# The order of the last attentions: both halves of attention 0, then both halves of attention 1

## The edit

`GROUPS` is put in the order attention, half, group. So every pass is followed by one for the other half, and the context is fetched three times after the first instead of once; the events of these pieces get the pass's number. The normalised rows of every pass but the first are made during an earlier pass and kept. Only the very first group's query projection is done input by input; the first ones of the other three passes now go output tile by output tile, with the scores of each put behind it, as in all other groups.

```diff
-GROUPS = [(hf, att, g) for hf in range(NH) for att in (0, 1) for g in range(NG)]
+GROUPS = [(hf, att, g) for att in (0, 1) for hf in range(NH) for g in range(NG)]
+PASSES = [(hf, att) for att in (0, 1) for hf in range(NH)]
...
-KEPT_NORMS = {(0, 1, NG - 1): ("X", 1, 0), (1, 0, 1): ("M", 0)}
-KEPT_UNTIL = {(0, 1, NG - 1): ("X", 1, 0), (1, 1, NG - 1): ("M", 0)}
+KEPT_NORMS = {(0, 0, NG - 1): ("X", 1, 0), (1, 0, 1): ("X", 0, 1), (0, 1, 1): ("X", 1, 1), (1, 1, 1): ("M", 0)}
+KEPT_UNTIL = {(0, 0, NG - 1): ("X", 1, 0), (1, 0, NG - 1): ("X", 0, 1), (0, 1, NG - 1): ("X", 1, 1), (1, 1, NG - 1): ("M", 0)}
...
     def q_projection(group):
         tag = ("X", *group, "q")
         use(tag)
-        if group[2] == 0:
+        if group == GROUPS[0]:
             do("linear_by_input", tag)
             done(tag)
         for co in range(CT):
-            if group[2]:
+            if group != GROUPS[0]:
                 do("linear", tag, co)
...
-        context = [("ctx_next", hf + 1, n) for n in range(HB * CT)] if after and after[0] != hf else []
+        context = [("ctx_next", PASSES.index((hf, att)) + 1, n) for n in range(HB * CT)] if after and after[0] != hf else []
...
-            if after[0] == hf and after[1] != att:
-                items(first[:2])
-                linear(("X", *group, "o"))
-                norm = items(first[2:], late_norm(("X", hf, 1)))
-                items(values(after, 1), norm)
-            elif after in KEPT_NORMS:
+            if after in KEPT_NORMS:
                 items(first[:2])
                 norm = items(first[2:], late_norm(KEPT_NORMS[after]))
                 linear(("X", *group, "o"))
...
-            def ctx_next(hf, n):
+            def ctx_next(to, n):
                 if n < 0:
-                    next_piece(hf, 0)
-                    next_piece(hf, 1)
+                    if to > 1:
+                        q.wait_ge(*HI.at("next", to - 1, HB * CT - 1))
+                        q.wait_ge(*LO.at("next", to - 1, HB * CT - 1))
+                    next_piece(to, 0)
+                    next_piece(to, 1)
                 elif n + 2 < HB * CT:
-                    q.wait_ge(*HI.at("next", n))
-                    q.wait_ge(*LO.at("next", n))
-                    next_piece(hf, n + 2)
+                    q.wait_ge(*HI.at("next", to, n))
+                    q.wait_ge(*LO.at("next", to, n))
+                    next_piece(to, n + 2)
```

More of the change, by code:

```diff
@@ L626, in make_plan @@
         after = GROUPS[i + 1] if i + 1 < len(GROUPS) else None
-        context = [("ctx_next", hf + 1, n) for n in range(HB * CT)] if after and after[0] != hf else []
+        context = [("ctx_next", PASSES.index((hf, att)) + 1, n) for n in range(HB * CT)] if after and after[0] != hf else []
         if context:
-            do("ctx_next", hf + 1, -1)
+            do("ctx_next", context[0][1], -1)
         items(keys(group, 1, 2), [("split_rows", KEPT_UNTIL[group], ct) for ct in range(CT)] if group in KEPT_UNTIL else [])
@@ L946, in banks_of @@
             if kind == "X":
-                return [0, 1, 2, 7] if name == "q" and tag[3] == 0 else [0, 1, 2]
+                return [0, 1, 2, 7] if name == "q" and tag[1:4] == GROUPS[0] else [0, 1, 2]
             return [0, 1, 2] if name == "in" else [5, 6, 7]
@@ L1246, in value @@
                 weights_ready(blk)
-                ctx_ready(group[0], bb)
+                ctx_ready(group, bb)
                 claim(bank, (KV_LO, (group, "v", bb, c)))
@@ L1254, in value, with ctx_ready @@
                 m.then_inc(*TILE.mark(group, "v", bb, c))
-            def ctx_ready(hf, bb):
-                key = ("ctx", bb) if hf == 0 else ("next", bb * CT + CT - 1)
+            def ctx_ready(group, bb):
+                n = PASSES.index(group[0:2])
+                key = ("next", n, bb * CT + CT - 1) if n else ("ctx", bb)
                 q.wait_ge(*LO.at(*key))
@@ L1573, in ctx_next @@
                 bb, ct = divmod(n, CT)
-                q.wait_ge(*CTX3[n % 2].at(n))
-                q.wait_ge(*TILE.at((hf - 1, 1, NG - 1), "k", bb, HG - 1))
-                e.activation(ctx_pair[0][:, bb, ct, :], ctx_raw[:, n % 2, :], ACT.Copy).then_inc(*HI.mark("next", n))
+                q.wait_ge(*CTX3[n % 2].at(to, n))
+                q.wait_ge(*TILE.at((*PASSES[to - 1], NG - 1), "k", bb, HG - 1))
+                e.activation(ctx_pair[0][:, bb, ct, :], ctx_raw[:, n % 2, :], ACT.Copy).then_inc(*HI.mark("next", to, n))
             def bias_rows(i):
@@ L1878, in split_ctx, with ctx_next @@
                 minus(e, ctx_pair[1][:, bb, :, :], stages[bb], ctx_pair[0][:, bb, :, :]).then_inc(*LO.mark("ctx", bb))
-            def ctx_next(hf, n):
+            def ctx_next(to, n):
                 if n >= 0:
                     bb, ct = divmod(n, CT)
-                    q.wait_ge(*HI.at("next", n))
-                    minus(e, ctx_pair[1][:, bb, ct, :], ctx_raw[:, n % 2, :], ctx_pair[0][:, bb, ct, :]).then_inc(*LO.mark("next", n))
+                    q.wait_ge(*HI.at("next", to, n))
+                    minus(e, ctx_pair[1][:, bb, ct, :], ctx_raw[:, n % 2, :], ctx_pair[0][:, bb, ct, :]).then_inc(*LO.mark("next", to, n))
             def bias_rows(i):
@@ L2094, in move_row, with next_piece, ctx_next @@
                                 row_pair[:, part, :].bitcast(F32)).then_inc(*VROW[p].mark(i, part))
-            def next_piece(hf, n):
+            def next_piece(to, n):
                 bb, ct = divmod(n, CT)
-                e.dma_start(ctx_raw[:, n % 2, :], ctxT[hf * HB + bb, :, ct, :]).then_inc(*CTX3[n % 2].mark(n))
-            def ctx_next(hf, n):
+                e.dma_start(ctx_raw[:, n % 2, :], ctxT[PASSES[to][0] * HB + bb, :, ct, :]).then_inc(*CTX3[n % 2].mark(to, n))
+            def ctx_next(to, n):
                 if n < 0:
-                    next_piece(hf, 0)
-                    next_piece(hf, 1)
+                    if to > 1:
[3 more added lines that the diff above has]
+                    next_piece(to, 1)
                 elif n + 2 < HB * CT:
-                    q.wait_ge(*HI.at("next", n))
-                    q.wait_ge(*LO.at("next", n))
-                    next_piece(hf, n + 2)
+                    q.wait_ge(*HI.at("next", to, n))
+                    q.wait_ge(*LO.at("next", to, n))
+                    next_piece(to, n + 2)
             def linear(tag, co):
```

## The program it belongs to

```python
def _forward(x, xf_1, xf_2, ...):
    res = x
    h = _layer_norm(x, ln1_scale, ln1_offset)
    x = res + _cross_attention(h, xf_1, wq1, bq1, wk1, bk1, wv1, bv1, wo1, bo1, bias_k1, bias_v1)
    res = x
    h = _layer_norm(x, ln2_scale, ln2_offset)
    x = res + _cross_attention(h, xf_2, wq2, bq2, wk2, bk2, wv2, bv2, wo2, bo2, bias_k2, bias_v2)
    h = _layer_norm(x, ln_mlp_scale, ln_mlp_offset)
    h = jax.nn.gelu(h @ w_fc1 + b_fc1, approximate=False) @ w_fc2 + b_fc2
    return x + h
```

## Where the time went without the edit

| | |
|---|---|
| time, median of 3 (lowest, highest) | 3149.02 us (3144.25, 3151.54) |
| the profiled execution's own time; its span | 3145.03 us; 3143.1 us |
| TensorE busy | 2914.5 us, 93% of the span |
| VectorE busy | 1736.7 us, 55% |
| ScalarE busy | 1202.7 us, 38% |
| GpSimd busy | 752.1 us, 24% |
| share of TensorE in the chain that ended last | 76% |
| bytes read from HBM | 141.90 MB, 46 GB/s over the span with the 1.84 MB written |

### Its profile

The page is one execution under the profiler, slowest core; times in us unless marked ns, Lnnn a source line. Parts: engine busy times, 40 slices in busy tenths (PEclk is TensorE's granted clock), DMA queues, the critical chain, the costliest instruction groups (busy, mean ns, idle before and its releaser), DMA issues.

```text
span 3143.1 us, 36977 instructions
## 1 busy us (share of the span) xinstructions
PE 2914.5 (93%) x14360; PEld 2234.6 (71%) x14360; DVE 1736.7 (55%) x3416; ACT 1202.7 (38%) x2704; POOL 752.1 (24%) x364
## 2 busy tenths in 40 slices
PE   8988998998997899999899999899999999999899
PEld 4533443443443688888798888788888788888788
DVE  1138868488894455555465456465464555464542
ACT  1132322222233344444454345444453444453442
POOL 0026646365563111111111211111111111111010
PEclk9988899998998899999999999999999999999999
DMA  4311011020112000101100111110110101101110
GB/s 190 153 55 38 27 52 41 27 81 3 39 55 105 14 28 28 54 28 34 48 28 27 41 41 47 60 41 28 41 41 28 41 27 42 37 32 41 41 42 36
DMA packets 28476, 146.23 MB, mean 47 GB/s; under 512 B 5184, under 2 KB 10304, under 8 KB 13840
## 3 DMA queue, kind: packets, MB, share of 16 engines
q1 hardware_dynamic: 28304, 143.88, 13.1%
HBM read 141.90 MB, written 1.84 MB: 46 GB/s over the span
## 4 chain that ended last, share of the span: by engine, by line
PE 76%; DVE 13%; ACT 7%; issue 3%; POOL 1%; DMA 0%; SPq 0%; ACTq 0%; DVEq 0%; POOLq 0%
PE ps L1044 17%; PE ps L1138 13%; PE ps L1251 5%; PE ps L1253 5%; PE ps L1252 5%; PE ps L1270 4%; PE ps L1268 4%; PE ps L1269 4%; PE ps L1305 3%; DVE scratch L1921 3%; ACT w_hi L1347 2%; PE ps L1178 2%; PE ps L1292 2%; PE ps L1218 2%; PE ps L1207 2%
## 5 line engine op out<-in xcount | busy, mean ns | idle before, releaser
L955 POOL TENSOR_TENSOR w_lo<-raw,w_hi 128x2048 fp32r<-128x2048 f32 (+1 forms) x72 | 313.1, 4348 | 1758.6 <-ACT w_hi L1347 1758.6
L1268 PE MATMUL ps<-ctx_hi,w_hi 128*128 128x376 f32 x1024 | 349.6, 341 | 3.3 <-DVE q_lo L1688 2.6
L1269 PE MATMUL ps<-ctx_lo,w_hi 128*128 128x376 f32 x1024 | 344.9, 337 | 0.0
L1270 PE MATMUL ps<-ctx_hi,w_lo 128*128 128x376 f32 x1024 | 344.2, 336 | 0.0
L1251 PE MATMUL ps<-w_hi,ctx_hi 128*128 128x512 f32 (+1 forms) x768 | 308.1, 401 | 9.1 <-DVE ctx_lo L955 5.5
L1988 POOL TENSOR_TENSOR buf<-buf,r 128x896 f32<-128x896 f32 x128 | 270.4, 2114 | 179.5 <-DVE buf L1836 152.3
L1252 PE MATMUL ps<-w_lo,ctx_hi 128*128 128x512 f32 (+1 forms) x768 | 304.1, 396 | 0.0
L1253 PE MATMUL ps<-w_hi,ctx_lo 128*128 128x512 f32 (+1 forms) x768 | 303.2, 395 | 0.0
L1628 ACT ACTIVATE scratch<-ps,soft 112x376 f32<-112x376 f32 x256 | 147.1, 574 | 405.0 <-DVE soft L1917 404.7
L1836 DVE TENSOR_TENSOR_SCAN buf<-w,ps 128x448 f32<-128x448 f32 x256 | 268.8, 1073 | 9.3 <-PE ps L1218 4.0
L1305 PE MATMUL ps<-pt,v_hi 128*128 128x224 f32 (+1 forms) x768 | 217.6, 318 | 49.6 <-DVE pt L955 49.6
(11 more groups left out here) (279 smaller groups left out, 6072.1 us busy)
## 6 DMA issues: line engine op xcount, KB each, us to landing
raw<-weights SPq DMA_DIRECT2D x72, 1024.0 KB, 4.8
plain<-weights SPq DMA_DIRECT2D x40, 1024.0 KB, 4.8
ctx_raw<-ctxT SPq DMA_DIRECT2D x16, 188.0 KB, 2.5
r<-ctxT SPq DMA_DIRECT2D x3, 752.0 KB, 7.8
k<-ctxT SPq DMA_DIRECT2D x3, 752.0 KB, 10.5
w<-ctxT SPq DMA_DIRECT2D x3, 752.0 KB, 13.2
v<-ctxT SPq DMA_DIRECT2D x3, 752.0 KB, 15.7
x<-xT SPq DMA_DIRECT2D x2, 896.0 KB, 13.9
```

The costliest lines, as they stand in the source:

```text
L955: return e.tensor_tensor(dst, src, hi.bitcast(F32), ALU.subtract)
L1268: e.matmul(ps[:, bank, 0:SP], hi, ctx_pair[0][:, bb, ct, :], start=ct == 0, stop=False)
L1269: e.matmul(ps[:, bank, 0:SP], hi, ctx_pair[1][:, bb, ct, :], start=False, stop=False)
L1270: m = e.matmul(ps[:, bank, 0:SP], lo, ctx_pair[0][:, bb, ct, :], start=False, stop=ct == CT - 1)
```

## Expected

TensorE, busy 93% of the span, was taken as the bound, with little but its gaps to win. Removing 41 us and adding 11 us left 30 us of gain: 3149 - 30 = 3119 us, 8 times in 10 between 3108 and 3134 us.

## Timing with the edit

The edit saved 0.60% of the run time.

The changed kernel takes 3129.66 us (median of 4, 3128.29 to 3133.02), the kernel before in the same comparison 3148.78 us. The ratio is 0.9940, with a 95% interval from 0.9928 to 0.9953: 19 us less, with 15 to 23 us in the interval. The profiled execution took 3133.02 us, its span is 3131.2 us.

A forecast was written before the change was run, and what follows sets the result against it.

The forecast's parts named there:

- the two waits that should vanish: TensorE's late-stage waits at pass starts: 18.9 us for the first probabilities, mostly removed, and 9.6 us for normalised rows, removed.
- 18.9 us for the first probabilities: Late stage, pass starts: three TensorE waits before the probabilities' transposes; projections in four parts between scores remove most.
- 9.6 us for the norm: Pass starts: two TensorE waits for normalised rows of the attention just finished; removed, as rows come from a pass further back.
- 11 us of lost clock: Behind five long TensorE gaps the granted clock falls; 2.2 us taken for each, 11 us in all, counted as removed.
- The small waits that parts and moved norms leave: Small waits kept by interleaved projections and the two moved norms; 4 us taken back from the gain.
- The added reloads: Two more context reloads beside a pass's last group, 16 pieces each on ScalarE and VectorE: 3.3 us more, 7 us for two.
- ScalarE and VectorE have room: Beside a pass's last group, both engines were said to have room for the added reloads' copies and subtractions.
- The reason for the long first wait: Pass starts, 18.9 us in three waits: first query projection done whole, four heads' scores following with nothing between.
- The rival that did not come: Reloads in the weights' load queue delay weights or first keys some 20 us at two boundaries; about 3160 us; slower: 0.03.

## Review

### Why the prediction was right, and where it was off

**The main cause.** The first query projections of passes two to four now go in four parts between scores, and that is the whole gain. With this part of the change alone, in the old order of passes, the kernel took 3128.14 us; with the order alone 3151.21 us; with both 3127.59 us; with neither 3152.02 us, all in one comparison. The direction, the time (3129.66 us inside 3108 to 3134 us) and the two waits that should vanish were forecast rightly; the size was put at 30 us and is 19 us, 24 us when measured again.

**What was removed: right.** The forecast counted 30.1 us of TensorE's waits at the starts of passes (18.9 us for the first probabilities, 9.6 us for the norm, 1.6 us) and 11 us of lost clock behind them. All of those waits are gone in the trace after, the granted clock at the starts is 1.00 where it was 0.66, and the lost clock was some 10 us.

**The small waits that parts and moved norms leave: mis-sized.** The forecast took back 4 us for them; they are about 11.5 us, and this is the term that makes the forecast gain too large. With projections in parts alone, the waits for the turned probabilities rose from 48.3 to 54.4 us and a small row by 0.6 us, 6.7 us together: each pass start now has waits (0.7 and 1.2 us) behind its first weighings. With the new order and the moved norms as well, but without the two added reloads, the same row stood at 56.1 us, and the linear products waited 2.3 us more for the values' low part and 0.8 us more for the keys': 4.8 us more. Which of the moved norms and the new neighbours of the passes these come from, no run parts.

**The added reloads: about right.** The forecast read 3.3 us for one from the reload that the kernel had, and put two at 7 us. With the two left out (passes three and four then work on the context that the first reload left, in pass three the other half's), TensorE's waits were 6.7 us less, 5.5 us of them scores waiting for the keys' low part; the stretch of fifteen groups of heads from the first group's start to the last one's was 7.8 and 8.5 us shorter than in the two traces of the changed kernel, and the time was 5.9 us less. Both terms together: 18 us of new waits where 11 us were forecast, so the fifteen groups gained 21.0 us (1798.9 to 1777.9 us) and not 30 us.

**The order's own gain was eaten.** The 9.6 us for the norm, which the forecast counted as gain, did go with the new order. But with whole projections and the new order, 12.3 us of other waits had come, 7.0 us of them scores waiting for the keys' low part, and the kernel was no faster.

**The reason why a reload costs anything was not seen.** The forecast said that ScalarE and VectorE have room for the added pieces. That is true by their busy shares (VectorE 55% of the span before, 56% after) and beside the point. One subtraction of each reload took 3.9 us instead of 0.54 us because it began while GpSimd was subtracting a weight block, and the next key's low part stood behind it in VectorE's queue. With three pieces of each reload begun two items later, the longest took 0.55 us, the 7.4 us in which scores waited for the keys' low part were gone, and the kernel took 3122.68 us, 28 us less than the kernel before in the same comparison. The Trainium skill, "SBUF — State Buffer", section "SBUF: two separate sides", says that VectorE and GpSimd share one pair of ports, held for a whole instruction by whoever starts first, while an operation of VectorE with two SBUF inputs waits for a GpSimd operation that reads SBUF. The trace agrees: the piece reads two SBUF tiles and ended 0.4 us after GpSimd's.

**The reason for the long first wait was half right.** The forecast put the 6.3 us at each start down to the whole projection and the four heads' scores that follow it with nothing between them. That was 2.4 us of each 6.3 us. The other 3.9 us came from the next weight block's split, which the whole projection releases at once: 1.9 us on ScalarE ahead of the first exponential, and then GpSimd's part, behind which the scaling of the first probabilities took 2.6 to 4.0 us instead of 0.42 us. With the split moved behind the first scores and nothing else changed, the kernel took 3134.88 us against 3150.73 us before, 16 us less for the place of one call. Some 4.6 us of these lie at the very first pass, which the change does not touch; about 11 us lie at the three starts that it does, where projections in parts brought 18.9 us in the same fifteen groups (one trace each). So more than half of the gain could be had without parts.

**The rival that did not come.** By the forecast's rival, the added reloads would hold up the weights through the queue of loads that both share, and the time would be about 3160 us. No row of TensorE's waits in the trace after names the split weights or a load, and the time went down.

**The tail.** In the profiled execution, the part behind the last group's start took 7.2 us more than before, with equal waits and a granted clock of 0.87 in a stretch of 50 us that had 1.00. In a second trace of the same kernel it was 0.93 and the tail 3.3 us shorter. This is part of why the two profiled spans differ by only 11.9 us where the medians differ by 19 us: the profiled execution of before was 3.8 us below its median, that of the changed kernel 3.4 us above. The tail took 277.4 to 279.3 us in the three traces of kernels with the old order and 280.5 to 284.6 us in the five with the new, so some 3 to 4 us of the forecast gain may be lost there; that is one trace for each kernel, two for the changed one, and no run shows a cause.

### What to carry to other kernels

A change can hold two parts of which one does the work: here doing each alone showed that the reordering, which gave the change its name, was worth 0, and the finer cutting of three projections that came with it 24 us. Before work is moved to engines "with room", look at which of its instructions will meet a long one on GpSimd, and what stands behind them in VectorE's queue. And where the first results of a stage are waited for, see what the queues hold ahead of them: a preparation that is merely early can be the wait.

### What the runs showed of the hardware

VectorE's scaling of probabilities (one SBUF input, 112 x 376 elements, float32) takes 0.42 us. In the trace of the kernel before, 29 of them began between 1180 and 2900 us while GpSimd's subtraction of a weight block (4.5 to 4.6 us) ran: each ended about 0.2 us after it, at up to 4.00 us. The subtraction that makes `ctx_lo`, with two SBUF inputs, ended 0.41 us after it in the same way (3.89 us), and that of `q_lo` 0.48 us (1.57 us). Reductions and `k_lo`, which read PSUM, kept their 0.54 and 0.6 us in such stretches. GpSimd's own subtraction did not grow: 4.5 to 4.6 us in all these rows.

A load of ScalarE's function table did not matter for the first wait: in the kernel before it stood ahead of the exponential at the second pass's start (1.28 us) and not at the third's, and the wait was 6.3 us at both: the scaling took 2.57 us at the one and 4.00 us at the other, and ended 0.2 us after GpSimd's subtraction at both. The Trainium skill, "ScalarE: Activation LUTs", section "What ACT_TABLE_LOAD costs", gives 1283 ns for the load itself, and the trace agrees.
